# FFN weights looked up by one-hot products on TensorE inside the attention stage

## What was changed

The look-up becomes a product. Eight weights that share a column of indices lie on 8 x 16 partitions: SyncE writes each index row to 16 partitions (the indices are cast to bf16 by GpSimd and pass through DRAM), VectorE compares all of them at once with the partition's entry number, 128 x 4224 in bf16, and TensorE multiplies each of 33 one-hot blocks of 128 x 128 by a 128 x 24 matrix that holds the table in three bf16 parts for each of eight weights. VectorE adds the three parts by three reductions that read PSUM, and their result is the weight in float32. Each unit does a quarter of its head's share. GpSimd's adds are gone. The products use the two PSUM banks of the latent projections, which the next unit's projection so waits for. The weights go to DRAM in two arrays in another order, with finer pieces, and the next stage reads them so. Raw buffers of two attention weights are now one, and the experts' stage has some semaphores merged and an unused switch taken out.

```diff
 GU_W = 2 * KT * P
-F_W = GU_W + DIM
-LUT_W = FT * F_W
+LUT_W = FT * (GU_W + DIM)
 LUT_CHUNK = LUT_W // HEADS
+SAME = P // LUT
+GU_COLS, D_COLS = 2 * FT * P // HEADS, DIM // HEADS
+GROUPS = GU_COLS // SAME
+BLOCKS = GROUPS + FT
+LPARTS = 3
+HALF_BLOCKS = (BLOCKS + 1) // 2
 TOP = int(SEQ * 0.3)
 ROUNDS = (TOP - 1) // 8
 AFF_SCALE = 1.0 / (float(np.sqrt(np.float32(32))) * 4)
...
             ch.link(dve.tensor_tensor(g["tmp"][:, 2:3], g["tmp"][:, 0:1], g["th"][:, 1:2], ALU.mult))
             ch.add(dve.tensor_scalar(g["mix"][:, 1:2], g["tmp"][:, 2:3], 0.25, None, ALU.mult))
+            dve.wait_ge(s_lut, 64)
+            for c in range(LPARTS):
+                ch.link(dve.tensor_scalar(g["lutm"][:, c, :], own[:, :], entry[:, 0:1], None, ALU.mult))
+                if c < LPARTS - 1:
+                    ch.link(dve.tensor_copy(entry_hi[:, :], entry[:, :]))
+                    ch.link(dve.tensor_tensor(entry[:, :], entry[:, :], entry_hi[:, :], ALU.subtract))
 def phase_attention(nc, a, x_sb, xT, kvT, kv, ident, g):
...
             wq_f = wq[:, :, :].rearrange("p k n -> p (k n)")
+            def replicate(h, b):
+                u = h * 4 + b
+                need(sp, s["onehot_made"], u)
+                stand(sp)
+                if b == 0:
+                    need(sp, s["idx_out"], h * 16)
+                stand(sp)
+                for r in range(SAME):
+                    row = a["idxh"][bass.ds(h, 1), b * SAME + r, :]
+                    sp.dma_start(idxr[r * LUT:(r + 1) * LUT, :], row.broadcast_to([LUT, BLOCKS * P]))\
+                        .then_inc(s["idx_rep"], 16)
             def weights(h):
                 need(sp, s["q_full"], h * 4)
                 load(wq_f, a["wq"], h, "wq_in")
-                need(sp, s["wc_hi"], h)
-                need(sp, s["wc_lo"], h)
-                load(wc_raw[:, :], a["wc"], h, "wc_in")
+                need(sp, s["w2_hi"], h)
+                need(sp, s["w2_lo"], h)
+                load(part_raw[:, :], a["wc"], h, "wc_in")
                 if isinstance(h, int) and h == 0:
                     sp.dma_start(rot[:, :, :], a["rot"]).then_inc(s["rot_in"], 16)
-                need(sp, s["w2_hi"], h)
-                need(sp, s["w2_lo"], h)
-                load(w2_raw[:, :], a["w2"], h, "w2_in")
+                replicate(h, 0)
                 need(sp, s["qp_full"], h * 4)
                 load(w1[:, :], a["w1"], h, "w1_in")
-                need(sp, s["picked"], h * LUT)
-                load(idx[:, :], a["idx"], h, "idx_in")
+                sp.wait_ge(s["wc_hi"], h + 1)
+                sp.wait_ge(s["wc_lo"], h + 1)
+                stand(sp)
+                load(part_raw[:, :], a["w2"], h, "w2_in")
+                if not (isinstance(h, int) and h == HEADS - 1):
+                    need(sp, s["idx_cast"], h)
+                    stand(sp)
+                    load(idx[:, :], a["idx"], h + 1, "idx_in")
                 need(sp, s["kept_made"], h)
                 need(sp, s["tanh_done"], h)
                 load(aff[:, :], a["aff"], h, "aff_in")
+                for b in range(1, BATCH):
+                    replicate(h, b)
             def body(h):
                 weights(h)
...
-            def pick_add(h, k):
-                pool.wait_ge(s["picked"], h * LUT + k + 1)
-                if k == 0:
-                    need(pool, s["w_out"], h * 16)
-                    stand(pool)
-                    pool.tensor_copy(wsum[:, :], pick[:, 0, :]).then_inc(s["pick_added"], 1)
-                else:
-                    pool.wait_ge(s["pick_added"], h * LUT + k)
-                    pool.tensor_tensor(wsum[:, :], wsum[:, :], pick[:, k % PICKS, :], ALU.add)\
-                        .then_inc(s["pick_added"], 1)
+            def cast_indices(h):
+                pool.wait_ge(s["idx_in"], h * 16 + 16)
+                need(pool, s["idx_out"], h * 16)
+                stand(pool)
+                pool.tensor_copy(idxh[:, :], idx[:, :]).then_inc(s["idx_cast"], 1)
...
-                        pick_add(h, k)
+                        low_part(wc, part_raw, "wc", h + 1)
+                    if b == 0 and not (isinstance(h, int) and h == HEADS - 1):
+                        cast_indices(h)
                     if not (isinstance(h, int) and u == 0):
                         ctx_low(u - 1)
-                    for k in range(between, min(k1, k0 + 4)):
-                        pick_add(h, k)
                     if not (isinstance(h, int) and u == UNITS - 1):
                         ab_add(u + 1)
                         c_add(u + 1)
-                    for k in range(k0 + 4, k1):
-                        pick_add(h, k)
             loop(pool, body)
...
             def evac_ctx(u):
                 act.wait_ge(s["ctx_full"], u + 1)
                 need(act, s["o_full"], u * 4)
-                act.activation(ctx_raw[:, :], ps_t[1][:, :], ACT.Copy).then_inc(s["ctx_copied"], 1)
+                act.activation(ctx_raw[:, :], ps_t[1][:, :], ACT.Copy).then_inc(s["ctx_evac"], 1)
                 act.activation(ctx[:, 0, :], ps_t[1][:, :], ACT.Copy).then_inc(s["ctx_evac"], 1)
+            def store_indices(h):
+                act.wait_ge(s["idx_cast"], h + 1)
+                act.dma_start(flat_indices(a["idxh"][bass.ds(h + 1, 1), :, :].rearrange("o q n -> (o q) n")), idxh[:, :])\
+                    .then_inc(s["idx_out"], 16)
             def store(h):
                 act.wait_ge(s["kept_made"], h + 1)
                 act.dma_start(a["kept"][bass.ds(h, 1), :, :].rearrange("o p n -> p (o n)"), kept[:, :])\
                     .then_inc(s["aff_out"], 16)
-                act.wait_ge(s["pick_added"], h * LUT + LUT)
-                act.dma_start(a["lutw"][:, bass.ds(h * LUT_CHUNK, LUT_CHUNK)], wsum[:, :])\
-                    .then_inc(s["w_out"], 16)
+                act.wait_ge(s["lut_added"], h * 4 + 4)
+                act.dma_start(a["lutgu"][:, :, bass.ds(h * GU_COLS, GU_COLS)], w_gu[:, :, :]).then_inc(s["w_out"], 16)
+                act.dma_start(a["lutd"][:, :, bass.ds(h * D_COLS, D_COLS)], w_dn[:, :, :]).then_inc(s["w_out"], 16)
             def high_part(w, raw, name, h, last_read, n):
                 act.wait_ge(s[name + "_in"], h * 16 + 16)
                 need(act, s[last_read], n)
                 act.activation(w[:, 0, :], raw[:, :], ACT.Copy).then_inc(s[name + "_hi"], 1)
...
                         pe.wait_ge(s["wc_hi"], h + 1)
                         pe.wait_ge(s["wc_lo"], h + 1)
                     pe.wait_ge(s["q_evac"], u + 1)
-                    need(pe, s["cc_mul"], u)
+                    need(pe, s["lut_added"], u)
                 for r in rs:
                     if which == 1:
                         if r == 0:
...
                 tr.then_inc(s["t_full"], 1)
+            def look_up(h, b):
+                u = h * 4 + b
+                pe.wait_ge(s["onehot_made"], u + 1)
+                pe.wait_ge(s["cc_mul"], u + 1)
+                for j in range(BLOCKS):
+                    r, n = divmod(j, HALF_BLOCKS)
+                    mm = pe.matmul(ps_r[r][:, n * LPARTS * SAME:(n + 1) * LPARTS * SAME], onehot[:, j * P:(j + 1) * P],
+                                   g["lutm"][:, :, :].rearrange("p c r -> p (c r)"), start=True, stop=True)
+                mm.then_inc(s["lut_full"], 1)
...
                         context(u - 1, pb)
                     scores(u, b, 0)
                     scores(u, b, 1)
+                    look_up(h, b)
                     if not last:
                         q_heads(u + 1, nb, nh)
                     scores(u, b, 2)
...
-            def pick_entry(h, k):
-                if k == 0:
-                    dve.wait_ge(s["idx_in"], h * 16 + 16)
-                need(dve, s["pick_added"], h * LUT + k + 1 - PICKS)
-                dve.tensor_scalar(pick[:, k % PICKS, :], idx[:, :], float(k), g["lut"][:, k:k + 1], ALU.is_equal,
-                                  ALU.mult).then_inc(s["picked"], 1)
+            def spread(h, b):
+                u = h * 4 + b
+                dve.wait_ge(s["idx_rep"], (u + 1) * 16 * SAME)
+                need(dve, s["lut_full"], u)
+                dve.tensor_scalar(onehot[:, :], idxr[:, :], g["which"][:, 0:1], None, ALU.is_equal)\
+                    .then_inc(s["onehot_made"], 1)
+            def sum_parts(h, b):
+                u = h * 4 + b
+                dve.wait_ge(s["lut_full"], u + 1)
+                if b == 0:
+                    need(dve, s["w_out"], h * 32)
+                stand(dve)
+                n = (BLOCKS - HALF_BLOCKS) * LPARTS * SAME
+                first = ps_r[0][:, 0:HALF_BLOCKS * LPARTS * SAME].rearrange("p (j c r) -> p j r c", c=LPARTS, r=SAME)
+                second = ps_r[1][:, 0:n].rearrange("p (j c r) -> p j r c", c=LPARTS, r=SAME)
+                w_b = w_gu[:, b, :].rearrange("p (g r) -> p g r", r=SAME)
+                rest = GROUPS - HALF_BLOCKS
+                dve.tensor_reduce(w_b[:, 0:HALF_BLOCKS, :], first, AX, ALU.add)
```

(110 more changed lines are left out.)

71 lines of the change are left out of this document (31 added, 40 removed).

## What the kernel has to compute

```python
def _ghost_linear(x, idx, lut):
    w = lut[idx]                                 # 16 entries
    return jnp.einsum('bsh,oh->bso', x, w)
...
def _L0_ffn_ref(x, lut, gate_idx, up_idx, down_idx):     # HIDDEN 512, INTER 1376
    gate = _ghost_linear(x, gate_idx, lut)
    up = _ghost_linear(x, up_idx, lut)
    h = jax.nn.silu(gate) * up
    return _ghost_linear(h, down_idx, lut)
...
x = x + tanh(g_xattn[0]) * _L0_xattn_ref(_layernorm(x), ctx_512, ...)      # latent attention, 16 heads, RoPE
x = x + tanh(g_ffn[0])   * _L0_ffn_ref(_layernorm(x), lut, gate_idx, up_idx, down_idx)
x = x + tanh(g_xattn[1]) * _L1_xattn_ref(ctx_512, _layernorm(x), ...)      # top-153 affinity mix
x = x + tanh(g_ffn[1])   * _L1_ffn_ref(_layernorm(x), ...)                 # 64 experts, top 8
```

## Where the time went without the edit

| | |
|---|---|
| time, median of 3 | 2920.97 us (2919.85 to 2934.31) |
| the profiled execution | 2907.7 us, span 2905.9 us |
| TensorE products busy | 2479.3 us, 85% of the span |
| VectorE busy | 2395.7 us, 82% |
| GpSimd busy | 1694.8 us, 58% |
| ScalarE busy | 1091.3 us, 38% |
| load of looked-up weights, issue to landing | 12.2 us each, 11 of them |

### Profiler output for the unedited kernel

How to read it: one execution, slowest core, us unless ns; L and a number is a source line. 1 busy time by engine, 2 the same in 40 slices (tenths; PEclk the granted TensorE clock), 3 DMA queues, 4 the chain that set the end, 5 groups by cost and what they waited for, 6 DMA issues and landing times. The chain is left out here.

```text
span 2905.9 us, 39863 instructions
## 1 busy us (share of the span) xinstructions
PE 2479.3 (85%) x12312; PEld 1818.2 (63%) x12312; DVE 2395.7 (82%) x3613; ACT 1091.3 (38%) x1963; POOL 1694.8 (58%) x1049
## 2 busy tenths in 40 slices
PE   4788888888887888888788887999993999999997
PEld 2455555545555554555455556887783899999997
DVE  4399999999999999999999994457656788888885
ACT  2423223222332232333233233333330566666664
POOL 0176666667666566766666673444341577777774
PEclk7999989999999999999999998999996999999999
DMA  8400010010011001001000104010011899999996
GB/s 262 163 22 26 25 36 11 25 36 15 21 36 36 11 25 36 14 23 36 26 21 25 36 1 161 1 44 15 29 44 70 270 271 266 269 265 268 269 265 130
DMA packets 100835, 262.00 MB, mean 90 GB/s; under 512 B 11104, under 2 KB 19680, under 8 KB 100320
## 3 DMA queue, kind: packets, MB, share of 16 engines
q1 hardware_dynamic: 61024, 173.31, 17.8%
q0 software_dynamic: 28672, 67.13, 10.7%
q10 hardware_dynamic: 11008, 20.19, 2.0%
HBM read 193.21 MB, written 67.37 MB: 90 GB/s over the span
## 5 line engine op out<-in xcount | busy, mean ns | idle before, releaser
L478 POOL TENSOR_TENSOR wsum<-wsum,pick 128x1056 f32<-128x1056 f32 x240 | 638.4, 2660 | 68.3 <-DVE pick L808 51.5
L808 DVE TENSOR_SCALAR pick<-idx,g_lut 128x1056 f32<-128x1056 int32 x256 | 449.0, 1754 | 0.0
L536 ACT ACTIVATE attn<-ps_s,nmax 128x512 f32<-128x512 f32 x256 | 174.8, 685 | 715.0 <-DVE nmax L758 715.0
L462 POOL TENSOR_TENSOR qrot<-prod 128x512 f32<-128x512 f32 x128 | 162.4, 1291 | 330.5 <-DVE prod L742 330.5
L115 PE MATMUL ps_s<-kvT,qp 128*128 128x512 f32 x256 | 123.7, 483 | 245.8 <-ACT attn L536 206.8
L1478 POOL DMA_INDIRECT out<-y_e,rows x128 | 223.9, 1749 | 98.3 <-DMA out<-y_e,rows 44.4
L115 PEld LDWEIGHTS ps_s<-kvT,qp 128*128 128x128 f32 x256 | 51.7, 202 | 351.3 <-ACT attn L536 257.5
L612 PE MATMUL ps_q<-xT,wq 128*128 128x512 f32 x512 | 232.1, 596 | 8.8 <-DMA wq<-in_wq 8.8
L674 PE MATMUL ps_t<-attnT,kv 128*128 128x512 f32 x512 | 230.3, 593 | 0.8 <-ACT attnT L545 0.8
L788 DVE MAX8 top<-left 128x8 f32<-128x512 f32 x304 | 209.1, 688 | 14.8
L790 DVE MATCH_REPLACE8 left<-top,left 128x512 f32<-128x512 f32 x288 | 194.0, 674 | 0.0
(11 more groups left out here) (224 smaller groups left out, 7184.6 us busy)
## 6 DMA issues: line engine op xcount, KB each, us to landing
raw_g<-in_w_gate SPq DMA_DIRECT2D x64, 512.0 KB, 6.2
raw_u<-in_w_up SPq DMA_DIRECT2D x64, 512.0 KB, 8.5
raw_d<-in_w_down SPq DMA_DIRECT2D x64, 512.0 KB, 5.8
idx<-in_idx SPq DMA_DIRECT2D x16, 528.0 KB, 3.6
via_lutw<-wsum ACTq DMA_DIRECT2D x16, 528.0 KB, 2.8
lw<-via_lutw SPq DMA_DIRECT2D x11, 768.0 KB, 12.2
fold<-in_woT ACTq DMA_DIRECT2D x4, 1024.0 KB, 21.3
x_sb<-in_x SPq DMA_DIRECT2D x4, 1024.0 KB, 18.4
```

Of the source, the lines that this page charges most:

```text
L478: pool.tensor_tensor(wsum[:, :], wsum[:, :], pick[:, k % PICKS, :], ALU.add)\
L536: act.activation(attn[:, b % 2, j, :], ps_s[j % 2][:, :], ACT.Exp, bias=nmax[:, b % 2, j:j + 1], accum_out=esum[:, b % 2, j:j + 1]).then_i ...
L808: dve.tensor_scalar(pick[:, k % PICKS, :], idx[:, :], float(k), g["lut"][:, k:k + 1], ALU.is_equal, ALU.mult).then_inc(s["picked"], 1)
```

## Forecast, written ahead of the run

VectorE was taken to set attention's pace, TensorE close behind; the limit would move to TensorE. 64 units at 2.5 us less save 160 us, less 10 us for start-up: 2921 - 150, about 2770 us, range 2700 to 2855 us.

## On the chip

The kernel now needs 6.3% less time.

The kernel with the change took 2742.34 us (median of four executions, 2741.34 to 2743.59), the kernel before beside it 2926.89 us. The ratio is 0.9369, with a 95% interval of 0.9339 to 0.9400: 184.6 us less. The forecast was 2770 us with a range of 2700 to 2855 us. The profiled execution took 2741.34 us, its span is 2739.4 us. The kernel before is less steady than the one after: its executions range from 2907.7 us, at a mean granted TensorE clock of 0.940, to 2951.2 us at 0.914, so that a difference from it can be off by some 20 us.

A forecast was written before the change was run, and what follows sets the result against it.

The forecast's parts named there:

- The step that failed: Attention, GpSimd: the four adds removed from each unit, 10.6 us, were not on the path, so their removal was credited nothing.
- 4 x 1757 ns: Attention, VectorE: the four picks removed from each unit, at 1.757 us each, 7.03 us in all.
- VectorE's new work: Attention, VectorE: compare 2.75 us and sum of parts 1.3 us added per unit; VectorE falls about 3.0 to 20.6 us.
- the sums: Attention, VectorE: three reductions over 792 PSUM columns, priced from the maxima's 678 ns for 512, 1.3 us a unit.
- the bf16 compare that served as the measure: Attention, VectorE: rate of 1332 ns for 2048 columns, giving the 4224-column one-hot compare 2.75 us.
- TensorE's products: Attention, TensorE: 33 small products add 1.2 to 1.6 us a unit, raising its work from 20.7 to about 22.1 us.
- A unit was forecast at 22.5 us: Attention: one head of one batch falls from 25.0 to 22.5 us, 2.5 us less, 160 us over 64 units.
- Ten microseconds: Attention: allowance of 10 us for the first replicas of the indices and the finer transfers, estimated from a 12.2 us load.
- The experts' stage did not change: Experts' stage: only its semaphores are renamed, so no change in time.
- the limit moves to TensorE: Attention: TensorE, at about 22.1 us a unit with little to wait for, becomes the limit instead of VectorE at 20.6 us.
- The forecast's way to a slower kernel: Attention, VectorE: compare at the pick's rate takes 7.03 us, kernel about 3000 us; chance of slower 0.07.

## Review

### Why the prediction was right in its time and wrong in parts of its reasoning

The main cause of the gain: VectorE set the pace of attention, and the change took 4.9 us a unit off it, from 24.1 us busy (378.07 of 400 us, times 25.47 us a unit) to 19.1 us (335.48 of 400, times 22.81). A unit is one head of one batch, 64 in all. With eight compares of 649 ns a unit given back to VectorE, and GpSimd left without its adds, the changed kernel went from 2742 to 2866 us and VectorE was 96% busy again. With as much adding given back to GpSimd as before, and VectorE left as it was, it took 2747 us.

The step that failed: the prediction said that GpSimd's adds, 10.6 us a unit, were not on the path, and so gave nothing for their removal. With the adds alone taken out of the kernel before, and every pick (VectorE's instruction for one table entry) still made, the kernel took 2640 us, 287 us less than 2927 us. With the picks alone taken out and the adds kept it took 2540 us, and with neither 2538 us. So the adds cost little by their own length; they cost because they run beside VectorE's picks. A pick took 1757 ns beside them and 1049 ns without, and two top-k steps 2651 and 1218 ns against 692 and 476 ns: 3.5 us of VectorE's time in each unit. No wait on GpSimd stands before the picks in the trace of before; the price is inside their duration. The forecast could leave the adds out and still come near, because 4 x 1757 ns already held 2.8 of these 3.5 us, booked to the picks. Without the adds the mean step fell by 4.2 us, from 25.5 to 21.3 us; 0.6 us of it is idle time of VectorE, which fell as well.

The Trainium skill, "SBUF — State Buffer", section "Terms", says that VectorE and GpSimd arbitrate for one pair of ports as an exclusive lock, and that the loser is blocked. The trace agrees in that a pick took 1757 ns beside the adds and 1049 ns without; it also shows an operation that did not change, the maximum of eight, at 688 and 689 ns.

The terms of the sum:

- VectorE's new work was forecast at 2.75 us for the compare and 1.3 us for the sums. It measured 1.31 and 1.26 us, and VectorE fell by 4.9 us a unit where 3.0 us were forecast. The compare was mis-sized: the bf16 compare that served as the measure has two tensors as inputs, 0.65 ns a column; this one has one tensor and a scalar for each partition, 0.31 ns a column. For the sums, 792 columns at 678 ns for 512 make 1.05 us; the 1.3 us holds another 0.25 us for which no row stands, and that it came near 1.26 us is luck.
- TensorE's products were forecast at 1.2 to 1.6 us and took 0.99 us. They were to raise its busy time from 20.7 to 22.1 us a unit, and it measured 20.9 us (367.16 of 400, times 22.81), where it had been 21.1 us by the same count. So its other work became shorter: a latent product took 425 to 440 ns before and 391 to 392 ns after.
- A unit was forecast at 22.5 us, down from 25.0 us. By the starts of all 64 units it was 25.47 us and became 22.81 us. The fall, 2.66 us, is near the 2.5 us of the forecast; the old step was counted too short. That it came so near is in part luck: the 22.5 us were 22.1 us of TensorE's work and 0.4 us of waiting, and the 22.81 us are 20.9 and 1.9 us.
- Ten microseconds were allowed for starting the look-up. The first unit begins 11.6 us later, but the time from the start of the last unit to the end is 10.7 us shorter, so little of it was left in the sum; why that part is shorter stays open. The experts' stage did not change, as forecast (663.1 and 663.2 us).

The forecast said that the limit moves to TensorE with little to wait for. It moved, but the waits are not little. In the middle of a head a unit takes 21.63 us, and 19.70 us without any look-up: 1.0 us is the products, 0.9 us is TensorE waiting for the last rotary sum, which takes 2.05 us beside VectorE's compare and 1.27 us without it. Moving the compare behind the first top-k steps made these units 20.63 us and the kernel 2704 us. And the step from one head to the next takes 27.7 us, against 21.2 us without a look-up; VectorE stands about 4.3 us at the start of the loop's body there, and TensorE waits behind it. The products and these two waits are most of the 205 us that the new look-up costs, where the old one cost 389 us.

The forecast's way to a slower kernel was a compare at the rate of the picks, 7.03 us; 1.31 us were measured. The Trainium skill, "VectorE: DVE Perf Modes", section "The perf-mode tier table (the rule you actually need)", gives a tensor_scalar on bf16 in SBUF four times the base rate and a tensor_tensor twice. The trace agrees with the order, 0.31 against 0.65 ns a column.

### What to carry to other kernels

Before an instruction's duration is put into a sum, ask what ran beside it on the other engines: here 40% of a pick's time (0.71 of 1.76 us) came of GpSimd's adds, and adds with no wait on the path cost 287 us. The same question goes to what is added: a fast compare placed beside a short GpSimd operation that TensorE needs cost 39 us until it was moved by a few instructions. To price the parts of a swap, run each alone: picks alone 103 us, adds alone 3 us, both 389 us.

### What the runs showed of the hardware

A pick's duration in the kernel before and in the one without adds, one line of each (minimum, median, maximum in ns):

```profile
L808 DVE TENSOR_SCALAR pick<-idx,g_lut x256: 749/1474/2829, 133.5 to 1741.4; 128x1056 f32<-128x1056 int32 x128
```

```profile
L805 DVE TENSOR_SCALAR pick<-idx,g_lut x256: 743/1115/1854, 133.0 to 1476.4; 128x1056 f32<-128x1056 int32 x128
```

The same instruction takes up to 2829 ns beside the adds, up to 1854 ns without them, and 743 ns at the least. Two kinds of maxima did not change: the row maxima, which read PSUM, took 678 ns in the kernel before and 678 ns without the adds, and the maximum of eight, from SBUF, 688 and 689 ns. In the other direction a short GpSimd sum took 1267 ns, and 2049 ns when it ran beside the one-hot compare.

The wait at the start of the loop's body was not expected. On average VectorE stood 1.2 us there in the kernel before and in the one without the adds, 4.3 us after, 4.5 us with the compare moved, 2.0 us with its old load put back. In the kernels without picks or without any look-up, whose body for VectorE is shorter, it shows no such wait, and the DMA queue that brings instructions moved far less. That queue in the page of the kernel after and in that of the one without a look-up:

```profile
q14 instruction: 95, 0.78, 0.1%
```

```profile
q14 instruction: 29, 0.23, 0.0%
```

The 66 packets fewer are 4.7 for each of the loop's 14 turns. That VectorE waits for its own instructions there is inferred from this; the profile does not say for which engine a packet is, and no run changed the body's length alone. The Trainium skill, "Runtime: NRT & Kernel Launch", section "Instruction fetch mechanics", says that a taken branch whose target lies outside the two pages held must fetch it before it goes on; no run here shows which pages were held. The kernel before moved 94 packets on that queue, nearly as many as the kernel after, and why the wait is 1.2 us there and over 4 us here stays open.

TensorE's mean granted clock in 800 to 1200 us, as a share of the upper of its two levels (2.4 GHz, the lower is 1.2 GHz), was 0.94 in the kernel before, where TensorE idled 61.2 us ahead of the scores, 0.98 after and 1.00 without the adds, where it idled 22.1 us. A latent product took 425 to 440 ns on average before and 391 to 392 ns after. So TensorE's own work was longer in the kernel before. That VectorE's pace made it so is not shown: with VectorE's old load put back into the changed kernel, VectorE was 96% busy and TensorE idled 33.7 us ahead of the scores, and yet the clock was 1.00 and a latent product took 393 to 411 ns. How much of the gain is the clock was not separated.
